# Reordering the engines' work in the first layer of a two-layer gated network, with a shift split in two and maxima negated as they are taken

### Which function is being tuned?

```python
# step 1: channel attention, 4 heads of 64 channels, global and local
x = x + tanh(g_xattn[0]) * xattn(layernorm(x), ctx, ctx, ...)
scores = einsum('bhdn,bhen->bhde', q*wq + bq, k*wk + bk) * 256**-0.5
att    = softmax(scores) @ (v*wv + bv)        # for each of the two affines
return 2.0 * (att_global + att_local) * wp + bp
# step 2: transformer block on layernorm(x)
h   = layernorm(x) * w + b
h   = causal depthwise convolution of 3 taps over the rows
qkv = h @ attn_w                              # 16 heads of 16
q = q*cos + rotate_half(q)*sin;  k likewise   # rotary sums
p = softmax(where(causal, q @ k.T / 4, -1e30));  y = (p @ v) @ proj_w
# then a choice of one of four experts per row
```

### What was edited?

GpSimd takes a new order: first the norm of the convolution's sequence, then a wait until VectorE has ended the taps, then the key affines; both rotary sums and the low parts of half 0 come ahead of the power of the second norm, and the scatter comes last. VectorE does the taps ahead of the norm of x. TensorE does the channel scores after `scores(1, 2)` and ahead of `scores(0, 2)`. The maxima are negated by the reduction itself and written straight into one slot of the queries; the second slot, the four small instructions of each half and the clearing of the slots are gone, and the first score product reads 48 rows of a head's 64. The copy of the transposed queries with their maxima goes from VectorE to ScalarE. The row of shifts is rounded to fp32r by a second ScalarE copy, VectorE takes the low part, and two fp32r products over all 512 columns stand for four fp32 products of 128 columns.

```diff
@@ gpsimd @@
+            def taps_through(s):
+                pool.wait_ge(conv_step, done(s, 4, 3))
...
                 work(a, x_power)
+                work(r, first_norm)
+                work(r, taps_through)
                 work(a, keys_affine)
-                work(r, first_norm)
                 work(e, x2_power)
                 work(r, rope_add, 0)
                 work(a, bias_share)
-                work(a, x1_power)
-                work(e, scatter)
                 work(r, rope_add, 1)
                 work(r, low_parts, 0)
+                work(a, x1_power)
                 work(r, low_parts, 1)
+                work(e, scatter)
                 work(e, left)
@@ scalar @@
                 nc.scalar.copy(mixT[:, :, :], ps_ch[:, 0:C].rearrange("p (a n) -> p a n", a=PAIRS))
-                nc.scalar.copy(shift_row[:, :], ps_ch[0:1, C:2 * C]).then_inc(mix_sb, 1)
+                nc.scalar.copy(shift_row[:, :], ps_ch[0:1, C:2 * C])
+                nc.scalar.copy(shift_parts[0][:, :], ps_ch[0:1, C:2 * C]).then_inc(mix_sb, 1)
...
+            def peaks_turned(s, half):
+                act.wait_ge(m_ps[half], done(s))
+                nc.scalar.copy(qT[half][:, :, :], ps_att[half][:, :, :].rearrange("p b (i n) -> p (b i) n", n=T)).then_inc(mT_done[half], 1)
...
                 work(e, u2_turned)
+                work(s, peaks_turned, 0)
+                work(s, peaks_turned, 1)
                 work(s, probs_exp, 0, 0)
@@ vector @@
+            def shift_split(s):
+                dve.wait_ge(mix_sb, done(s))
+                nc.vector.tensor_tensor(shift_parts[1][:, :], shift_row[:, :], shift_parts[0][:, :].bitcast(F32), ALU.subtract) \
+                    .then_inc(shift_low, 1)
...
-                nc.vector.tensor_reduce(to, ps_att[half][:, :, :].rearrange("p b (i k) -> p b i k", k=w),
-                                        AX.X, ALU.max).then_inc(s_max[half], 1)
-            def minus_peaks(s, half):
...
-            def peaks_turned(s, half):
...
-                nc.vector.memset(qs[half][:, :, :, 3 * HD:3 * HD + 2].bitcast(F32), 0.0)
+                ch, w = (0, P) if n == 0 else (1, T)
+                heads = slice(0, HH) if n == 0 else slice(4 * n - 4, 4 * n)
+                minus = qs[half][:, ch, heads, PARTS].rearrange("p (i r) -> p r i", r=2)
+                nc.vector.tensor_reduce(minus, ps_att[half][:, :, :].rearrange("p b (i k) -> p b i k", k=w),
+                                        AX.X, ALU.max, negate=True).then_inc(s_max[half], 1)
...
                 work(a, x_stats)
+                work(r, conv_taps)
                 work(a, x_norm)
-                work(r, conv_taps)
...
-                work(s, minus_peaks, 0)
...
-                work(s, minus_peaks, 1)
-                work(s, peaks_turned, 0)
-                work(s, peaks_turned, 1)
...
                 work(e, residual3)
+                work(a, shift_split)
                 work(a, residual1)
@@ tensor @@
-                        nc.tensor.matmul(to, ctxT[:, a, ch * P:(ch + 1) * P], mixT[:, a, :], start=True, stop=False)
-                        last = nc.tensor.matmul(to, ones_row[0:1, :], shift_row[0:1, a * P:(a + 1) * P], start=False, stop=True)
+                        nc.tensor.matmul(to, ctxT[:, a, ch * P:(ch + 1) * P], mixT[:, a, :], start=a + ch == 0, stop=False,
+                                         skip_group_check=True)
+                pe.wait_ge(shift_low, done(s))
+                for part in range(2):
+                    last = nc.tensor.matmul(ps_ch[:, :].rearrange("p (c n) -> p c n", c=CH), ones_row[0:1, :],
+                                            shift_parts[part][0:1, :].unsqueeze(1).to_broadcast([1, CH, C]), start=False, stop=part == 1,
+                                            skip_group_check=True)
...
-                        r = slice(par * SLOT, (par + 1) * SLOT)
+                        r = slice(par * SLOT, par * SLOT + PARTS)
...
-                pe.wait_ge(neg_step[half], done(s, 2, 1))
+                pe.wait_ge(s_max[half], done(s, 3, 2))
...
                 work(s, scores, 0, 1)
-                work(a, channel_scores)
                 work(s, scores, 1, 1)
                 work(s, scores, 1, 2)
+                work(a, channel_scores)
                 work(s, scores, 0, 2)
```

More of the change, by code:

```diff
@@ L53 @@
 HP = HH // 2
+PARTS = 3 * HD
 E0 = 4
@@ L157, in attention_layer @@
         out_b = sb("out_b", [P, PAIRS])
-        ones_row = sb("ones_row", [1, P])
+        ones_row = sb("ones_row", [1, P], F32R)
         zeros = sb("zeros", [P, C])
@@ L175, in attention_layer @@
         shift_row = sb("shift_row", [1, PAIRS * P])
+        shift_parts = [sb("shift_" + part, [1, PAIRS * P], F32R) for part in ("high", "low")]
         stats = [sb(f"stats{n}", [P, CH, 6]) for n in range(3)]
@@ L197, in attention_layer @@
         kT = halves("kT", [P, HP, T], F32R)
-        peak = halves("peak", [P, CH, 2, HP])
         probs = halves("probs", [P, 3, 2, BANK])
@@ L234, in attention_layer @@
         (x_step, x_rstd, xn_done, q_step, k_step, g_done, ctxT_ps, ctxT_done, soft_step, e_exp, e_bias,
-         mix_ps, mix_sb, x1_ps, x1_done) = [signal(n) for n in (
+         mix_ps, mix_sb, shift_low, x1_ps, x1_done) = [signal(n) for n in (
             "x_step x_rstd xn_done q_step k_step g_done ctxT_ps ctxT_done soft_step e_exp e_bias "
-            "mix_ps mix_sb x1_ps x1_done").split()]
+            "mix_ps mix_sb shift_low x1_ps x1_done").split()]
         (x1_step, x1_rstd, ratio_step, un_done, h0_done, uT_ps, hT_done, tap0, conv_step, qkv_ps, rot_done, rope_done, val_done) = [
@@ L240, in attention_layer @@
                 "x1_step x1_rstd ratio_step un_done h0_done uT_ps hT_done tap0 conv_step qkv_ps rot_done rope_done val_done").split()]
-        (hi_done, lo_done, q_ps, qT_done, k_ps, kT_done, s_ps, s_max, neg_step, m_ps, mT_done, t_ps, p_exp, y_ps, y_step) = [
+        (hi_done, lo_done, q_ps, qT_done, k_ps, kT_done, s_ps, s_max, m_ps, mT_done, t_ps, p_exp, y_ps, y_step) = [
             signals(n) for n in (
-                "hi_done lo_done q_ps qT_done k_ps kT_done s_ps s_max neg_step m_ps mT_done t_ps p_exp y_ps y_step").split()]
+                "hi_done lo_done q_ps qT_done k_ps kT_done s_ps s_max m_ps mT_done t_ps p_exp y_ps y_step").split()]
         (o_ps, x2_done, x2_step, x2_rstd, u2_done, u2T_ps, h2T_done, l_ps, route, r_ps, rows_left) = [
@@ L348, in _ @@
             nc.gpsimd.memset(g["power"][:, 4:6], 0.5)
-            nc.gpsimd.memset(ones_row[:, :], 1.0)
+            nc.gpsimd.memset(ones_row[:, :].bitcast(F32), 1.0)
             nc.gpsimd.memset(zeros[:, :], 0.0)
@@ L359, in _ @@
                 nc.gpsimd.memset(qs[half][:, :, :, :].bitcast(F32), 0.0)
-                nc.gpsimd.memset(ks[half][:, :, :, 3 * HD + 2:SLOT].bitcast(F32), 0.0)
-                last = nc.gpsimd.memset(ks[half][:, :, :, 3 * HD:3 * HD + 2].bitcast(F32), 1.0)
+                nc.gpsimd.memset(ks[half][:, :, :, PARTS + 1:SLOT].bitcast(F32), 0.0)
+                last = nc.gpsimd.memset(ks[half][:, :, :, PARTS:PARTS + 1].bitcast(F32), 1.0)
             last.then_inc(pads, 1)
@@ L724, in peaks @@
                 dve.wait_ge(s_ps[half], done(s, 3, n))
-                w = P if n == 0 else T
-                to = peak[half][:, 0, :, :] if n == 0 else peak[half][:, 1, :, 2 * n - 2:2 * n]
-                nc.vector.tensor_reduce(to, ps_att[half][:, :, :].rearrange("p b (i k) -> p b i k", k=w),
-                                        AX.X, ALU.max).then_inc(s_max[half], 1)
-            def minus_peaks(s, half):
[L732 to L743, removed]
-            def peaks_turned(s, half):
-                dve.wait_ge(m_ps[half], done(s))
-                nc.vector.tensor_copy(qT[half][:, :, :], ps_att[half][:, :, :].rearrange("p b (i n) -> p (b i) n", n=T)) \
-                    .then_inc(mT_done[half], 1)
-                nc.vector.memset(qs[half][:, :, :, 3 * HD:3 * HD + 2].bitcast(F32), 0.0)
+                ch, w = (0, P) if n == 0 else (1, T)
[3 more added lines that the diff above has]
+                                        AX.X, ALU.max, negate=True).then_inc(s_max[half], 1)
             def normalise(s, half):
```

### Where does the old version spend its time?

One profiled execution on the slowest core, in us unless ns is written; L12 is line 12 of the kernel. 1 busy time (PEld: TensorE's weight loads), 2 busy tenths in 40 slices (PEclk: granted clock), 3 DMA queues, 4 the chain that ended last, 5 costly groups with the idle time before them and its releaser, 6 DMA issues. The chain is left out here.

```text
span 987.1 us, 15665 instructions
## 1 busy us (share of the span) xinstructions
PE 746.7 (76%) x5304; PEld 596.5 (60%) x5305; DVE 583.4 (59%) x1257; ACT 264.7 (27%) x458; POOL 295.4 (30%) x304
## 2 busy tenths in 40 slices
PE   0445697879787887788840799999938479999996
PEld 0334565667565666566630588888827357777765
DVE  1485868786877869573633464445504367677761
ACT  1013060333333150415200112222201244444331
POOL 2154132241516151312012530000770554433310
PEclk9766786977778687868575899999969699999996
DMA  5920000000000000000008930000860101111000
GB/s 137 368 88 11 1 2 11 12 11 0 21 0 21 0 11 0 11 1 12 1 17 278 350 108 28 30 21 21 260 202 17 33 26 40 32 32 33 30 14 22
DMA packets 43060, 57.07 MB, mean 58 GB/s; under 512 B 8944, under 2 KB 37520, under 8 KB 42000
## 3 DMA queue, kind: packets, MB, share of 16 engines
q0 software_dynamic: 10304, 29.36, 9.0%
q1 hardware_dynamic: 28144, 25.11, 8.1%
q10 hardware_dynamic: 4576, 2.13, 0.9%
HBM read 41.13 MB, written 15.47 MB: 57 GB/s over the span
## 5 line engine op out<-in xcount | busy, mean ns | idle before, releaser
L1422 PE MATMUL eps<-high_w,ehT_high 128*128 x152 | 63.0, 414 | 29.0 <-POOL low_w L1278 15.5
L1371 DVE TENSOR_TENSOR act_rows<-act_rows,eps 128x512 f32<-128x512 f32 x38 | 25.9, 687 | 98.5 <-PE eps L1424 69.6
L727 DVE TENSOR_REDUCE peak<-ps_att 128x4 f32<-128x1024 f32 (+1 forms) x48 | 57.8, 1220 | 31.6 <-PE ps_att L953 31.5
L868 PE MATMUL ps_att<-identr,qs 128*128 128x128 f32 x256 | 38.4, 321 | 42.0 <-POOL ks L420 30.3
L538 ACT ACTIVATE probs<-ps_att 128x1024 f32<-128x1024 f32 x48 | 48.1, 1024 | 57.2 <-PE ps_att L976 55.7
L868 PEld LDWEIGHTS ps_att<-identr,qs 128*128 128x128 f32 x256 | 34.0, 181 | 48.4 <-issue 20.9
L1423 PE MATMUL eps<-low_w,ehT_high 128*128 x152 | 61.7, 406 | 0.0
L1424 PE MATMUL eps<-high_w,ehT_low 128*128 x152 | 61.5, 405 | 0.0
L1422 PEld LDWEIGHTS eps<-high_w,ehT_high 128*128 128x128 f32 x152 | 29.6, 195 | 38.4 <-issue 31.6
L925 PE MATMUL ps_qkv<-qkv_high,conv_high 128*128 128x512 f32 (+1 forms) x64 | 31.9, 498 | 26.3 <-DVE conv_low L706 24.4
L1278 POOL TENSOR_TENSOR low_w<-raw,high_w 128x1024 fp32r<-128x1024 f32 x18 | 42.9, 2392 | 15.1 <-DMA high_w<-in_L_ffn_expert_wv 15.0
(11 more groups left out here) (300 smaller groups left out, 2169.5 us busy)
## 6 DMA issues: line engine op xcount, KB each, us to landing
slots<-zeros SPq DMA_DIRECT2D x1, 8576.0 KB, 32.0
high_w<-in_L_ffn_expert_wv POOLq DMA_DIRECT2D x8, 1024.0 KB, 7.9
raw<-in_L_ffn_expert_wv POOLq DMA_DIRECT2D x16, 512.0 KB, 5.0
high_w<-in_L_ffn_expert_proj POOLq DMA_DIRECT2D x4, 1024.0 KB, 12.9
raw<-in_L_ffn_expert_proj POOLq DMA_DIRECT2D x8, 512.0 KB, 6.0
rows<-slots SPq DMA_DIRECT2D x19, 128.0 KB, 2.1
slots<-out_rows SPq DMA_DIRECT2D x19, 128.0 KB, 1.7
ctx_in<-in_ctx SPq DMA_DIRECT2D x8, 256.0 KB, 2.7
```

The costliest lines, as they stand in the source:

```text
L727: nc.vector.tensor_reduce(to, ps_att[half][:, :, :].rearrange("p b (i k) -> p b i k", k=w), AX.X, ALU.max).then_inc(s_max[half], 1)
L868: last = nc.tensor.transpose(ps_att[half][:, i // 2, at:at + P].bitcast(F32R), slots[half][:, ch, 2 * i:2 * i + 2, :].rearrange("p h e -> ...
L1422: nc.tensor.matmul(to, hT_high[lane][:, cc, :], high_w[:, these], start=cc == 0, stop=False)
```

### How long did it take before?

| what | before |
|---|---|
| time, median of 3 | 987.52 us |
| profiled execution | 988.86 us, span 987.1 us |
| TensorE busy, share of the span | 746.7 us, 76% |
| VectorE busy | 583.4 us, 59% |
| ScalarE busy | 264.7 us, 27% |
| GpSimd busy | 295.4 us, 30% |
| granted TensorE clock, 201.5 to 253.5 us | 0.80 |
| TensorE and VectorE busy in those 52 us | 42.22 and 41.54 us |

### Did it help?

Faster: a run takes 2.8% less time than it did.

The changed kernel took 960.71 us (median of 4 runs, 957.7 to 964.3) beside 987.84 us for the kernel before; the ratio is 0.9723, with a 95% interval of 0.9684 to 0.9763. The profiled execution took 959.41 us, its span 957.6 us.

The account below looks back on a forecast made before the run. The first layer's 54.1 us period was taken as bound alternately by TensorE (second turning to residual sum) and VectorE's list; 2.1 + 1.0 + 0.9 + 0.8 - 1.7 = 3.1 us, about seven periods, 21 us: 966 us, range 954 to 980.

Parts of the forecast that it names:

- 0.8 us a period: TensorE's stretch up to the residual sum: the shift's eight records of 1.9 us become two products, an estimated gain of 0.8 us.
- The border wait: Period border: TensorE's 4.85 us idle for GpSimd's low parts goes, mostly without gain, as the maxima hang on VectorE's list.
- 2.1 for the power: VectorE's list ahead of the norm of x: the 2.07 us wait for the power is filled with taps.
- 1.0 for the taps: VectorE's list: four taps, 3.83 us beside GpSimd's key affines, lose about 1 us once GpSimd stands still.
- The negation is worth 0.85 us: Ahead of the second turning of the queries: negating the maxima directly removes TensorE's wait of 0.85 us.
- the channel scores cost 1.7 us: TensorE: channel scores, 2.05 us, now precede half 0's last scores, whose maxima VectorE takes first; 1.7 us lost.
- VectorE's removed copies: VectorE: removed copies and small instructions lie mostly where it would wait for the residual sum anyway; no gain counted.
- The way to a slower kernel: Held-back key affines delay channel scores, TensorE stalls: net loss 2 us in each of seven periods, near 1001 us; chance 0.04.
- the sum of 3.1 us a period: First layer's loop: all terms, 2.1 + 1.0 + 0.9 + 0.8 - 1.7, gained in about seven periods' worth, 21 us.

### Why the time was right and the way to it was not

**The main cause.** The gain comes from the numeric part of the change, not from the new orders, and most of it from the stretch in which TensorE works almost without a gap, from the second turning of the queries to the residual sum. With the maxima negated in place, ScalarE's copies and the two shift products alone, the kernel took 961.2 us, as the whole change did (960.7 us), and on average over five periods 3.5 of its 4.4 us a period lay in that stretch; with the orders alone it took 985.4 us, ratio 0.9986 with an interval that holds 1. Of the numeric part, put by itself into the kernel before, the shift as two fp32r products gave 967.1 us, the maxima negated in place with ScalarE's copies (below: the maxima alone) 972.5 us, and moving the copies to ScalarE and nothing else 985.7 us, which can't be told from nothing. The first two add up to 37 us and together gave 26: they share a part.

The orders are not idle, they cancel. In the profiled executions, one of each kernel, the first to the last residual sum took 360.2 us before, 364.4 us with the orders alone, 331.5 us with the numeric part alone and 336.7 us with both; from the last sum to the end it was 580.4, 572.3, 582.6 and 576.6 us. So in the periods the orders cost 4 to 5 us, and behind the last sum, where the pipeline runs empty, they gave 6 to 8 us back.

**The shift, direct part.** In the kernel before, the channel's output products alternate with the shift's. In its timeline:

```profile
294.10 0.47 PE L904 MATMUL ps_ch<-mixT,ctxT 128*128 128x128 f32 x2
294.50 0.48 PE L905 MATMUL ps_ch<-shift_row,ones_row 1*128 1x128 f32 x2
...
296.57 0.49 PE L904 MATMUL ps_ch<-mixT,ctxT 128*128 128x128 f32 x2
296.99 0.48 PE L905 MATMUL ps_ch<-shift_row,ones_row 1*128 1x128 f32 x2
297.41 0.85 PE L999 MATMUL ps_att<-probs,vals 128*32 128x256 f32 x12
297.51 0.69 DVE L674 TENSOR_TENSOR xres<-xres,ps_ch 128x512 f32 x1 [6.42 <-PE ps_ch L905]
```

Each fp32 product leaves two records. These four products and four of the shift take 3.31 us, 0.41 us a product from start to start. In the changed kernel the four that are left start at 225.51 us and the shift at 226.57 us, 0.27 us a product; the shift's two fp32r products take 0.67 us, to 227.24 us; and the whole, to the residual sum, is 1.83 us against 3.41 us, both at full clock. The prediction named 0.8 us a period for putting two products in the place of the shift's four, from a busy time of 1.9 us. It is 1.6 us: the two new ones took 0.67 us, not the 1.1 us that this leaves them, and the four between them got quicker too. Eight periods of 1.6 us are 12.6 us.

**The clock, the step that the prediction left out.** It put the granted clock at nothing. Most of the rest of both parts is the granted clock. Busy time of TensorE and granted clock (third number) around the second turning, which lies at 277.09 us in the kernel before:

```profile
275.09:277.09 2.00, 0.76 (x6) 0.62 0.00 0
277.09:279.09 2.00, 2.00 (x10) 0.50 0.00 0
279.09:281.09 2.00, 1.94 (x5) 0.50 0.00 0
281.09:283.09 2.00, 1.85 (x9) 0.50 0.00 0
283.09:285.09 2.00, 2.00 (x14) 0.50 0.00 0
285.09:287.09 2.00, 2.00 (x13) 0.50 0.00 0
287.09:289.09 2.00, 2.00 (x15) 0.50 0.00 0
289.09:291.09 2.00, 1.64 (x20) 0.96 0.00 0
```

and at 268.97 us with the maxima alone:

```profile
266.97:268.97 2.00, 1.72 (x8) 0.50 0.00 0
268.97:270.97 2.00, 2.00 (x10) 0.50 0.00 0
270.97:272.97 2.00, 1.95 (x5) 0.50 0.00 0
272.97:274.97 2.00, 1.85 (x17) 0.88 0.00 0
274.97:276.97 2.00, 2.00 (x21) 1.00 0.00 0
276.97:278.97 2.00, 1.64 (x20) 1.00 0.00 0
```

Before, the whole chain behind the turning ran at 0.50, the 1.2 GHz level, for 12 us; with the maxima alone the clock is back at 2.4 GHz some 4 us behind the turning. TensorE's work between is the same, with no wait above 0.25 us in either. The same twelve value products then start within 1.50 us (274.87 to the first product of the masks at 276.37) where they took 2.69 us (284.00 to 286.69), and the stretch is 17.3 us against 20.4. It is so in four of five periods (17.2 to 17.3 us); in the other one the clock stayed low (0.71 on average) and the stretch took 20.2 us, about what it took before at that clock (20.4 us at 0.70). With the shift and the maxima it is 15.6 to 15.8 us in four of the last five periods. The shift alone shortens this stretch from 20.4 to 17.5 us, of which 1.6 us are its own products; in its execution the router's products and part of the value products ran at full clock too, and that is the rest. It was also steadier ahead of the turning: the stretch from the first maxima took 9.9 to 10.6 us in each of the five periods, where before it took 12.6 and 13.5 us in two of them, at 0.64 and 0.63. What brings the clock back early is not settled by these runs, only that it came back earlier with either half in most periods.

The clock is not the whole of it. With the orders alone, two such stretches had a granted clock of 1.00 throughout and still took 18.96 us, against 15.60 us in the changed kernel at 1.00. Of these 3.4 us the shift's products are 1.6; 1.4 us lie ahead of the mix, for which TensorE waited 0.78 us while VectorE's negations and copies stood in front of it. Before, at the low clock, TensorE came to the mix 14.1 us behind the turning and had no wait there; with nothing but the copies moved to ScalarE, the one stretch at 0.88 took 17.8 us. So each limit hid the other: the low clock hid VectorE's list, and where the clock was full, VectorE's list took its place.

The Trainium skill, "TensorE: Matmul & The Clock Gate", section "Wait — 56ns, not 53.3ns?", gives 426.7 and 215.7 ns from start to start for 512 columns at the two levels; this trace has 0.43 us at 0.50 (279.12 to 279.55) and 0.23 us at 1.00 (211.34 to 211.57 in the changed kernel), so it agrees at the low level and is a little slower at the high one.

**The border wait is mostly not worth its length.** Right, and mainly for the reason given, that the maxima hang on VectorE's list. TensorE started the queries 3.6 us earlier, and the first maxima came 1.6 us earlier. One link was overlooked: with only GpSimd's end of the period put back, the maxima came 1.9 us later again in the profiled execution, since the taps then waited 2.76 us for ScalarE's first tap, which stands behind its copies of the late rotary sum. The numeric part alone kept the wait of 4.85 us and was as fast as the whole change.

**VectorE gains 3.1 us ahead of the maxima (2.1 for the power, 1.0 for the taps).** Half wrong: 1.6 us. The taps did lose 2.0 us and the norm of x 0.9 us. But the key affines on GpSimd met the query affines instead, and these rose from 2.6 to 5.7 us. The step that failed is the silent one that a product of two tensors on VectorE doesn't suffer beside GpSimd. The Trainium skill, "SBUF — State Buffer", section "Who interferes with whom", states that a VectorE instruction with two inputs in SBUF contends with a GpSimd instruction that reads SBUF; this trace agrees (two affine products took 3.33 us beside GpSimd and 1.28 us without).

**The negation is worth 0.85 us and the channel scores cost 1.7 us.** The first was too small, and the second was put down to the wrong step. The maxima in place are worth 15.7 us alone, of which the wait is a small part (0.28 us of it are left there, and 0.74 us in the changed kernel) and the clock most. The orders lengthened the stretch from the first maxima to the turning from 11.6 to 13.2 us on average; putting only the channel scores back in the changed kernel took 0.5 us off it (12.5 to 12.0 us) and changed the time by nothing that shows (959.0 us). The loss came with the earlier arrival: TensorE waits 3.2 to 3.8 us, the granted clock behind the wait is 0.50, and the channel scores take 3.8 us against 2.05.

**VectorE's removed copies lie where it would wait anyway.** Right in the kernel before, whose clock is low there: moving them alone changed nothing that shows. Not so where the clock is full, as told above; there they stood ahead of the mix and TensorE waited for it.

**The way to a slower kernel** supposed that the held-back key affines would stall the channel scores. They didn't: in the loop TensorE didn't wait for them at all, only for the maxima ahead of them. The new orders did give back in the periods all that they brought there, in another way.

So the sum of 3.1 us a period met the measured 3.4 us by luck: two misses lay on opposite sides. The orders, counted at 1.4 us a period (2.1 + 1.0 - 1.7), cost 0.6 us a period when taken alone, and the numeric part, counted at 1.7 us (0.9 + 0.8), gained 4.1 us.

### What carries over to other kernels?

An engine that is made to arrive earlier at a wait that doesn't move only changes where it idles, and here TensorE's products behind the new idle time then ran at half clock: price a reordering by the stretch that ends last, and read the granted clock in it. Here small products that alternated with large ones cost the large ones time too; two cheaper ones at the end of the accumulation saved twice what was estimated from the busy time. The price of a part undone depends on what is left around it: in the changed kernel the taps' order was worth 10 us, and in the kernel before all three new orders together gave nothing. So run each half alone too: here one half gave everything.

### What did the runs show of the hardware?

- The low level of the clock falls on different instructions from period to period: in the changed kernel the stretch from the second turning to the residual sum took 15.6, 17.0 or 18.3 us with the same instructions. Where all of it had a granted clock of 1.00 it took 15.6 us; where the mean was 0.81, some 7 us of it at 0.50, it took 18.3 us.
- fp32 products of 128 columns with a contraction over one row, alternating with ones over 128 rows: 0.41 us a product from start to start in the mixed row, 0.27 us for the four large ones in a row, both at a granted 1.00.
- Two VectorE products of two tensors beside GpSimd's took 3.33 us in place of 1.28 us, and GpSimd's two sums there 3.39 us in place of 2.75 us beside the taps; VectorE's norm of x, one tensor with two scalars, took 2.67 us for two beside GpSimd against 0.73 us for the same shape with GpSimd idle.
